# Max subtraction and residual rows moved from TensorE to VectorE, bias as bf16 rows, and a new order of steps, in a three-stage decoder layer

**Trace summary.** One profiled execution on the slowest core, in us unless ns is written; L12 is line 12 of the kernel. 1 busy time (PEld: TensorE's weight loads), 2 busy tenths in 40 slices (PEclk: granted clock), 3 DMA queues, 4 the chain that ended last, 5 costly groups with the idle time before them and its releaser, 6 DMA issues. The chain is left out here.

```text
span 1096.2 us, 36623 instructions
## 1 busy us (share of the span) xinstructions
PE 899.0 (82%) x12310; PEld 669.6 (61%) x12311; DVE 830.0 (76%) x2211; ACT 609.9 (56%) x1325; POOL 652.6 (60%) x773
## 2 busy tenths in 40 slices
PE   3767889999999899889977875299999999999700
PEld 2545556666666575556654543188888888888600
DVE  5757788988998988798875444477878787878665
ACT  1331556665656565556555554166666666666445
POOL 0685565878788878687886344434444444444543
PEclk9888999999999999899999765599999999999955
DMA  9052121222212121212122100412222221121176
GB/s 273 17 126 48 28 49 38 55 51 55 60 46 62 48 55 46 50 45 50 41 53 50 27 21 20 94 53 59 58 58 60 58 58 58 58 58 58 37 240 222
DMA packets 145587, 72.44 MB, mean 66 GB/s; under 512 B 75072, under 2 KB 134848, under 8 KB 145472
## 3 DMA queue, kind: packets, MB, share of 16 engines
q1 hardware_dynamic: 125072, 40.79, 16.0%
q0 software_dynamic: 8704, 17.97, 5.0%
q10 hardware_dynamic: 11696, 12.08, 3.6%
HBM read 42.34 MB, written 28.48 MB: 65 GB/s over the span
## 5 line engine op out<-in xcount | busy, mean ns | idle before, releaser
L1532 POOL TENSOR_TENSOR prod_ev<-e_sb,q_v 128x512 f32<-128x512 f32 x256 | 294.3, 1179 | 55.0 <-ACT e_sb L877 27.9
L1134 DVE TENSOR_TENSOR prod_qk<-q_v,QKV 128x2048 f32<-128x2048 f32 x64 | 146.0, 2282 | 38.6 <-ACT q_v L869 38.6
L1588 POOL DMA_INDIRECT token_halves<-w_new,tok_i x144 | 140.9, 979 | 38.2 <-issue 32.4
L1556 POOL DMA_INDIRECT routed_rows<-xe,pos x128 | 128.0, 1000 | 36.5 <-issue 36.5
L923 ACT ACTIVATE q<-XT,tab 128x256 f32<-128x256 f32 x256 | 96.8, 488 | 70.6 <-PE XT L628 70.6
L1434 DVE TENSOR_TENSOR prod_ev<-prod_qk,prod_ev 128x1024 f16<-128x1024 f32 x72 | 88.2, 1225 | 55.8 <-issue 28.6
L1032 ACT ACTIVATE prod_qk<-QKV,silu_scale 128x512 f32<-128x512 f32 x144 | 95.4, 686 | 58.6 <-PE QKV L777 57.4
L777 PE MATMUL QKV<-k_t,w_hl 128*128 128x256 f16 x864 | 118.5, 274 | 0.1
L777 PE MATMUL ST<-k_t,w_hl 128*128 128x256 f16 x864 | 118.4, 274 | 0.0
L1216 DVE TENSOR_TENSOR sm<-ST,tab 128x1024 f32<-128x1024 f32 x64 | 78.1, 1221 | 46.2 <-PE ST L646 46.2
L1460 DVE SCALAR_TENSOR_TENSOR prod_qk<-ST,hid_scale,prod_qk 128x512 f32<-128x512 f32 x144 | 102.5, 744 | 9.7 <-ACT prod_qk L1032 9.5
(11 more groups left out here) (164 smaller groups left out, 1909.8 us busy)
## 6 DMA issues: line engine op xcount, KB each, us to landing
w_new<-routed_rows SPq DMA_DIRECT2D x72, 130.0 KB
prod_ev<-token_halves SPq DMA_DIRECT2D x16, 512.0 KB, 5.0
x_sb<-x SPq DMA_DIRECT2D x32, 128.0 KB, 2.4
x_res<-x SPq DMA_DIRECT2D x128, 32.0 KB
head_rows<-o_n SPq DMA_DIRECT2D x32, 128.0 KB, 2.0
o_t<-head_rows SPq DMA_DIRECT2D x64, 64.0 KB
ctx_sb<-ctx SPq DMA_DIRECT2D x32, 128.0 KB, 2.2
out<-prod_qk ACTq DMA_DIRECT2D x16, 256.0 KB, 4.2
```

Source lines behind the costliest of these rows:

```text
L1134: eng.tensor_tensor(prod_qk[:, u, :, :].rearrange("p d (i j) -> p d i j", j=NH), q.unsqueeze(3).to_broadcast([P, HD, NH, NH]), k.unsqueeze ...
L1532: ins = eng.tensor_tensor(prod_ev[:, u, q, :, :, 0:HD], e_sb[:, it.slot(2), u, 64 * q:64 * q + 64].rearrange("p (i j) -> p j i", j=4).unsq ...
L1556: eng.indirect_dma_start(out=xs, out_offset=bass.IndirectOffsetOnAxis(ap=pos[:, r, 2 * u + k:2 * u + k + 1], axis=0), in_=xe[:, r, u, k, : ...
L1588: eng.indirect_dma_start(out=halves, out_offset=bass.IndirectOffsetOnAxis(ap=tok_i[:, s, u:u + 1], axis=0), in_=yw[:, s, u, :], in_offset= ...
```

**Timings so far.**

| What | Before |
|---|---|
| Time, median of 3 runs | 1096.24 us (1091.43 to 1101.25) |
| Profiled execution: its time, its span | 1098.17 us, 1096.2 us |
| TensorE busy | 899.0 us (82% of the span) |
| VectorE busy | 830.0 us (76%) |
| GpSimd busy | 652.6 us (60%) |
| ScalarE busy | 609.9 us (56%) |
| Experts (stage B), about 715 to 1015 us | TensorE 295.8 of 300 us |

**Reference program.**

```python
x = _layernorm(x + _L0_attn_ref(x, L0_attn_Wq, L0_attn_Wk, L0_attn_Wv, L0_attn_Wo, L0_attn_bo), axis=-1)
x = _layernorm(x + _L0_xattn_ref(x, ctx_1024, ctx_1024), axis=-1)
x = _layernorm(x + _L0_ffn_ref(x, L0_ffn_gate, L0_ffn_experts_w1, L0_ffn_experts_w2, L0_ffn_experts_w3), axis=-1)

def _L0_attn_ref(x, Wq, Wk, Wv, Wo, bo):
    N, S, D = x.shape
    H = 16
    hd = D // H
    q = (x @ Wq.T).reshape(N, S, H, hd).transpose(0, 2, 1, 3)
    k = (x @ Wk.T).reshape(N, S, H, hd).transpose(0, 2, 1, 3)
    v = (x @ Wv.T).reshape(N, S, H, hd).transpose(0, 2, 1, 3)
    att = jnp.einsum('nqhd,nkhd->nhqk', q, k)
    att = jax.nn.softmax(att / jnp.sqrt(jnp.asarray(hd, x.dtype)), axis=3)
    out = jnp.einsum('nhqk,nkhd->nqhd', att, v).reshape(N, S, D)
    return out @ Wo.T + bo
```

**Modification.** VectorE now subtracts the row maximum from the scores in PSUM; TensorE did it with a matmul by a negative identity. VectorE adds the residual rows while it reads the projected rows from PSUM; TensorE added them with matmuls by the identity, and ScalarE copied the sum. The bias goes in as three bf16 parts that one bf16 matmul adds, where an f32 matmul was. VectorE computes the variance plus epsilon and the negated mean, and GpSimd multiplies that mean by the factor of the norm; before, GpSimd added epsilon and VectorE did the product. ScalarE now takes both gate weights as exponentials (two more activations) and copies the row ids, in place of VectorE and GpSimd. The order of operations in a step is new on all engines, and the pipeline is one step deeper.

```diff
-        "minus": -np.eye(P),
...
-    PE_LAGS, ACT_LAGS, DVE_LAGS, POOL_LAGS, SP_LAGS = 12, 12, 13, 10, 9
-    CTX_LAG, HEADS_LAG = 9, 8
+    PE_LAGS, ACT_LAGS, DVE_LAGS, POOL_LAGS, SP_LAGS = 13, 13, 14, 11, 9
+    CTX_LAG, HEADS_LAG = 9, 7
...
-        bo_sb = sb("bo_sb", [2 * P])
+        bo_sb, bo_rest, bo_rows = sb("bo_sb", [2 * P]), sb("bo_rest", [2, 2 * P]), sb("bo_rows", [2 * P])
+        bo_part, bo_bf = sb("bo_part", [2, 2 * P], BF16), sb("bo_bf", [2 * P], BF16)
...
-            def subtract_max(it):
-
-                wait(it, m_ready)
-                eng.matmul(SC[:, :].rearrange("p (i j) -> p i j", j=4), minus, m_sb[:, :].unsqueeze(2).to_broadcast([P, P, 4]),
-                           start=False, stop=True, skip_group_check=True).then_inc(sub_done, 1)
 
...
             def residual(it):
 
                 wait_ring(it, y_in, per=96)
-                wait_last(it, n_duo, (res1_ready, 1), (x2t_ready, 5))
-                eng.matmul(Y, const("first"), bo_sb[:, :], start=True, stop=False, skip_group_check=True)
+                wait_last(it, n_duo, (x2t_ready, 6))
+                wait_last(it, n_duo, (res1_ready, 1))
+                eng.matmul(Y, ones_bf[:, :], bo_bf[:, :], start=True, stop=False, skip_group_check=True)
                 for b in range(2):
 
                     for u in range(2):
-                        eng.matmul(Y[S * u:S * u + S, P * b:P * b + P],
+                        mm = eng.matmul(Y[S * u:S * u + S, P * b:P * b + P],
                                    o_t[:, it.slot(RING), u, 4 * b:4 * b + 4, :].rearrange("p g h -> p (g h)"),
-                                   wo_sb[:, :], start=False, stop=False, skip_group_check=True)
-                    mm = eng.matmul(Y[:, P * b:P * b + P], ident, x_res[:, it.slot(RING), b, :], start=False, stop=True,
-                                    skip_group_check=True)
+                                   wo_sb[:, :], start=False, stop=True, skip_group_check=True)
                 mm.then_inc(y_done, 1)
 
...
             def step(at):
                 spread_max(at)
-                if it := at(7):
-                    residual(it)
-                if it := at(10):
-                    ret_values(it)
                 if it := at(2):
                     scores(it, 0)
+                if it := at(4):
+                    sums(it, 0)
+                if it := at(10):
+                    before_ret_scores(it, 1)
+                if it := at(9):
+                    keys_across(it)
+                if it := at(10):
+                    ret_scores(it, 1)
+                if it := at(12):
+                    gates(it)
+                if it := at(2):
                     scores(it, 1)
                 if it := at(9):
                     queries_across(it)
                 if it := at(10):
+                    ret_values(it)
+                if it := at(2):
+                    half_over(it)
+                if it := at(0):
+                    tokens_across(it)
+                if it := at(11):
+                    rows_across(it)
+                if it := at(2):
+                    quarter_over(it)
+                if it := at(13):
+                    ranks(it)
+                if it := at(10):
                     own_heads(it)
-                if it := at(1):
-                    project(it)
                 if it := at(4):
-                    sums(it, 0)
+                    sums(it, 1)
+                if it := at(6):
+                    residual(it)
                 if it := at(9):
                     before_ret_scores(it, 0)
-                if it := at(11):
-                    rows_across(it)
+                if it := at(0):
+                    project(it)
                 if it := at(9):
                     ret_scores(it, 0)
-                if it := at(11):
-                    gates(it)
-                if it := at(0):
-                    tokens_across(it)
-                if it := at(12):
-                    ranks(it)
-                if it := at(2):
-                    half_over(it)
-                if it := at(4):
-                    sums(it, 1)
-                if it := at(8):
-                    keys_across(it)
-                if it := at(9):
-                    before_ret_scores(it, 1)
-                if it := at(2):
-                    quarter_over(it)
-                if it := at(9):
-                    ret_scores(it, 1)
-                if it := at(2):
-                    subtract_max(it)
 
...
+            def row_ids(it):
+
+                wait(it, w1_ready)
+                eng.copy(xe[:, it.slot(RING), :, :, P + 1],
+                                const("ids")[:, bass.ds(it.number() * 4, 4)].rearrange("p (u k) -> p u k", k=2)
+                                ).then_inc(id_ready, 1)
...
-            def residual(it):
-
-                wait(it, y_done)
-                wait(it, x1_ready, 2)
-                wait(it, stat1_ready, 2)
-                wait_last(it, n_duo, (x2t_done, 4), (y_done, 0))
-                eng.copy(res1[:, it.slot(2), :, :].rearrange("p u c -> p (u c)"), Y).then_inc(res1_ready, 1)
...
+            eng.wait_ge(small_in, 16 * 4)
+            link(eng.tensor_copy(bo_part[:, 0, :], bo_sb[:, :]))
+            link(eng.tensor_tensor(bo_rest[:, 0, :], bo_sb[:, :], bo_part[:, 0, :], ALU.subtract))
...
+            eng.tensor_copy(bo_bf[:, :], bo_rows[:, :]).then_inc(consts_ready, 1)
...
+            def subtract_max(it):
+
+                wait(it, m_ready)
+                sc = SC[:, :].rearrange("p (i j) -> p i j", j=4)
+                eng.tensor_tensor(sc, sc, m_sb[:, :].unsqueeze(2).to_broadcast([P, P, 4]), ALU.subtract).then_inc(sub_ready, 1)
 
...
+            def residual(it):
+
+                wait(it, y_done)
+                wait(it, x1_ready, 2)
+                wait(it, stat1_ready, 2)
+                wait_last(it, n_duo, (y_done, 0), (x2t_done, 5))
+                eng.tensor_tensor(res1[:, it.slot(2), :, :], Y.rearrange("p (b c) -> p b c", b=2),
+                                  x_res[:, it.slot(RING), :, :], ALU.add).then_inc(res1_ready, 1)
...
-            def norm_shift(c, d):
+            def variances(c, d):
 
                 slot = norm_slot(c, d)
-                wait_norms(c, d, rs_ready)
                 if c:
-                    wait(c, x1_ready, 2)
+                    wait(c, mv1_ready)
                 if d:
-                    wait(d, x2_ready, 2)
-                eng.scalar_tensor_tensor(out=nb[:, slot, :, :], in0=mv[:, slot, :, :, 0], scalar=-1.0, in1=rs[:, slot, :, :],
-                                         op0=ALU.mult, op1=ALU.mult).then_inc(nb_ready, 1)
+                    wait(d, mv2_ready)
+                wait_norms(c, d, nb_ready, 2)
+                eng.tensor_scalar(nm[:, slot, :, :], mv[:, slot, :, :, 0], -1.0, None, ALU.mult)
+                eng.tensor_scalar(ve[:, slot, :, :], mv[:, slot, :, :, 1], EPS, None, ALU.add).then_inc(ve_ready, 1)
 
             def mask(it, u):
 
...
             def step(at):
+                if it := at(1):
+                    products(it, 0)
+                if it := at(9):
+                    queries_by_cos(it)
+                    queries_by_sin(it)
+                if it := at(10):
+                    mask(it, 1)
+                if it := at(13):
+                    gate_weights(it)
+                if it := at(12):
+                    logits(it)
+                if it := at(2):
+                    score_max(it)
+                if it := at(12):
+                    top_values(it)
+                if it := at(14):
+                    counts(it)
+                if it := at(12):
+                    top_places(it)
+                if it := at(7):
+                    spread(it, res1, stat1, res1_ready, stat1_ready, mv1_ready)
+                    moments(it, 0, stat1, stat1_ready, mv1_ready)
+                if it := at(2):
+                    max_of_two(it)
                 if it := at(12):
                     one_hot(it)
+                if it := at(1):
+                    products(it, 1)
                 if it := at(13):
+                    places(it)
                     chosen_places(it)
-                if it := at(8):
-                    keys_by_cos(it)
-                if it := at(5):
-                    divide(it)
-                if it := at(8):
-                    spread(it, res1, stat1, res1_ready, stat1_ready, mv1_ready)
-                if it := at(13):
-                    counts(it)
                     positions(it)
-                if it := at(2):
-                    score_max(it)
-                if it := at(8):
-                    moments(it, 0, stat1, stat1_ready, mv1_ready)
                 if it := at(10):
                     second_residual(it)
                     spread(it, res2, stat2, res2_ready, stat2_ready, mv2_ready)
+                if it := at(8):
+                    keys_by_cos(it)
+                    keys_by_sin(it)
+                if it := at(10):
```

(167 more changed lines are left out.)

57 lines of the change are left out of this document (18 added, 39 removed).

**Effect.** Change in run time: +9.7%.

The changed kernel takes 1201.88 us (median of 10 runs, 1197.88 to 1205.31) where the kernel before takes 1097.39 us (median of 10). The ratio is 1.0965, with a 95% interval from 1.0927 to 1.1004: 104 us slower.

The account below looks back on a forecast made before the run. The pace was to pass from TensorE to VectorE, with a step of 16.8 us: 29 us gained over 32 steps, some 6 us given back in draining, about 1072 us, between 1036 and 1108 us 8 times in 10.

Parts of the forecast that it names:

- near 15.8 us: Filled part of stage A: VectorE's step, about 15.5 us before, comes out near 15.8 us and sets the pace.
- about a microsecond of waits: Filled part of stage A: waits added to VectorE's 15.8 us, making a step of 16.8 us.
- the strongest way to the other side: VectorE's all-SBUF operations held up by GpSimd: step 18 us or more, about 1115 us; slower by over 1%, chance 0.22.
- The max subtraction: VectorE gains a subtraction over 512 columns in PSUM, 0.68 us; TensorE loses 1.13 us a step.
- the residual add: VectorE gains an add like the other residual's, 0.41 us; TensorE loses the residual rows, 1.04 us a step.
- the two variance operations: VectorE's small variance operations, included in its step near 15.8 us without a size of their own.
- 14.4 was forecast: Filled part of stage A: TensorE's step falls from about 16.6 to about 14.4 us, bias left out.
- 16.8 was forecast: Filled part of stage A: a step after the change takes 16.8 us, with about a microsecond of waits.
- The forecast's step before the change: Filled part of stage A: 15 or 16 steps in 275 us, about 17.7 us each.
- the draining of the extra pipeline step: End of the pipeline: the extra step gives back some 6 us, as an estimate.
- the 29 us of the forecast: Stage A: 0.9 us gained in each of 32 steps, 29 us.

Follow-up runs that it names:

- the three with the old order: The kernel before, 1097.39 us; it with both query tables in PSUM and the query products one place earlier, 1112.95 us; it with gaps between GpSimd's products, 1094.22 us.

**Why the prediction was wrong.**

**The main cause.** The prediction said 1072 us; the kernel took 1201.88 us. In the new order VectorE's sine product of the queries (`xq_b`, the query rows times a table) starts just as GpSimd begins a run of six products without a pause, and it waits until the run is over: it took 7.5 to 7.6 us in nine of twelve steps of the filled part of stage A, 5.85 us on average, for an operation that takes 0.41 us alone. With a short semaphore gap after three of every four of GpSimd's products, and nothing else changed, the kernel took 1098.5 us: 103 of the 104 us are gone once the run is broken up. With both tables of the query products in PSUM, so that each product reads only one operand from SBUF, it took 1119.7 us; with the cosine table alone in PSUM it took 1197.6 us. So the wait hangs on the second SBUF operand of that one product.

The Trainium skill, page "SBUF — State Buffer", section "Who interferes with whom", says that a VectorE instruction with two SBUF inputs contends with a GpSimd instruction that reads SBUF, and that with one SBUF input, outside VectorE's two-port modes, it does not. The trace agrees: 0.41 us with the table in PSUM, in the midst of GpSimd's products, and 7.47 us with it in SBUF.

**Why the step loses more than the wait.** With the gaps the step is 6.7 us shorter (17.3 in place of 24.0 us), though the sine product itself is only 4.6 us shorter (1214 in place of 5847 ns on average). In the changed kernel the two engines take turns. While GpSimd multiplies, VectorE is held; when GpSimd is done, it needs the variances that VectorE computes far down in its order, and idles 7.9 us a step (94.8 us in 12 steps; with the gaps 0.7 us, 11.2 in 16). TensorE waits for the queries in between, and its granted clock falls: its busy time is 17.0 us a step (194.3 us of 275) where it is 14.8 with the gaps (235.0 of 275), at almost the same work. No run separates the two effects. Granted clock in four stretches around the wait, in the changed kernel:

```profile
core 0: us, PE busy (x) PEld busy (x) DVE busy (x) ACT busy (x) POOL busy (x), PEclk, DMA share, GB/s
399.00:403.00 4.00, 4.00 (x52) 2.27 (x43) 4.00 (x3) 2.31 (x9) 3.51 (x5) 1.00 0.36 56
403.00:409.00 6.00, 0.14 (x5) 0.04 (x1) 6.00 (x2) 1.24 (x4) 5.84 (x7) 0.84 0.32 77
409.00:413.00 4.00, 4.00 (x41) 3.29 (x41) 2.98 (x18) 0.22 (x2) 1.75 (x2) 0.50 0.10 33
413.00:416.00 3.00, 3.00 (x52) 2.79 (x56) 2.26 (x4) 2.39 (x6) 0.00 (x0) 0.85 0.00 0
```

After 6 us in which TensorE was all but idle (0.14 us busy), its clock is at half, the 1.2 GHz level, for the next 4 us, and over the 275 us the first transposes of the queries take 432 ns each on average, where they took 300 before.

**The step that failed.** The prediction put VectorE at "near 15.8 us" a step, with about a microsecond of waits; measured, VectorE was busy 21.1 us a step (241.59 us of 275), and a step took 24.0 us. The sum started from VectorE's busy time before and so carried over the wait that the query products had there (1.1 us in the cosine product, 1.2 in the sine product) as if it were their price, though it belongs to the place in the order. The prediction named the hold-up by GpSimd as the strongest way to the other side, and gave it 18 us a step and 1115 us. The direction was right; the size was not. It reckoned with one more pair of products held up as long as the cosine product had been, 1.1 us each. It did not read from the diff which run they would meet: GpSimd's new order has six products in a row right after the scatter of the first half, where two stood before, and the wait grows with that run (2.98 us beside two products that took 2.30 us, 7.47 us beside six that took 6.74).

**What was right, and what was luck.** The max subtraction took 0.70 us where 0.68 was estimated, the residual add 0.41 us as estimated; the two variance operations, put at nothing, took 0.34 us together. With both the gaps and the tables in PSUM, TensorE's busy time was 237.43 of 275 us, that is 14.6 us a step where 14.4 was forecast. That a step took 16.9 us there, where 16.8 was forecast, is in part luck: VectorE was busy 14.5 us of it (236.56 of 275 us), not 15.8, so neither engine's work fills the step, and over 2 us of it are waits where the forecast had one. The forecast's step before the change, 17.7 us, was half a microsecond short of the measured 18.2, and its sum, 1096 - 29 + 6, gives 1073 and not 1072; neither matters beside 104 us.

**The terms left out.** Outside the filled part, the prediction counted only the draining of the extra pipeline step, 6 us. Both ends of stage A cost more than that. First and last query product (`xq_b`) and the first expert matmul of stage B, in us of the profiled executions:

| Kernel | first `xq_b` | last `xq_b` | first expert matmul |
|---|---|---|---|
| before | 112.7 | 657.3 | 707.8 |
| changed | 130.3 | 756.0 | 816.6 |
| changed, with gaps | 130.9 | 648.4 | 708.3 |
| changed, with gaps and tables | 130.6 | 640.5 | 700.5 |

The rows behind the first three, from the views of one tile and of one line (count, shortest, median and longest in ns, first and last start in us):

```profile
L1198 DVE TENSOR_TENSOR xq_b<-x,tab x32: 410/414/3097, 112.7 to 657.3; 128x256 f32<-128x256 f32 x32
```

```profile
L1217 DVE TENSOR_TENSOR xq_b<-x,tab x32: 410/898/7631, 130.3 to 756.0; 128x256 f32<-128x256 f32 x32
```

```profile
L1218 DVE TENSOR_TENSOR xq_b<-x,tab x32: 410/426/2075, 130.9 to 648.4; 128x256 f32<-128x256 f32 x32
```

With gaps, the way from the first to the last query product is 27 us shorter than before (517.5 against 544.6 us), close to the 29 us of the forecast. But it begins 18 us later, and it ends 9 us farther ahead of stage B (59.9 against 50.5 us). The sum is nothing: 1098.5 us, 0.5% slower than before.

At the beginning, 4.1 of the 18 us are the new preparation of the bias rows: the first matmul waited for a transfer before and now waits for VectorE's last bias row, `bo_bf`. First matmul of the kernel before, then of the changed kernel with gaps:

```profile
7.13 0.66 PE L536 MATMUL XT<-tab,x_sb 128*128 128x128 f32 x2 [7.13 <-DMA x_sb<-x]
```

```profile
11.28 0.66 PE L536 MATMUL XT<-tab,x_sb 128*128 128x128 f32 x2 [11.28 <-DVE bo_bf L1076]
```

The other 14 us build up while the pipeline fills. The queries come one step later in it, but that this is the reason is not shown: the first product of the keys (`xk_a`), which stays 8 steps behind, also starts 18.7 us later (118.7 against 100.0 us).

At the end, the way from the last query product to GpSimd's last scatter is only 1.7 us longer (44.7 against 43.0 us). The other 7.7 us lie between that scatter (693.1 us, before 700.3) and the first expert matmul. There VectorE works out the tables that tell stage B which rows to fetch. It is the same chain of small instructions in both kernels, but from its first copy (`pad_i`) to its last (`tile_exp`) it takes 23.7 us with the gaps (679.4 to 703.1 us) and took 12.0 us before (684.1 to 696.1 us), because VectorE idles for half a microsecond to a microsecond between many of them:

```profile
696.14 0.18 DVE L1423 CAST tile_exp<-xk_a 1x72 int32<-1x72 f32 x1
```

```profile
703.10 0.19 DVE L1435 CAST tile_exp<-xk_a 1x72 int32<-1x72 f32 x1
```

Before, the fetch of the first routed rows began 3.3 us after the start of the last scatter (703.6 us); with the gaps it begins 0.8 us after the tables are done (704.1 us). All five kernels with the new order take 22 to 24 us for this chain, the three with the old order 12. Why VectorE idles there is not shown.

So even without the long wait the change brings no time; only with the tables in PSUM too does it come out about 1% faster, at 1084.7 us.

**What to carry to other kernels.**

When VectorE and GpSimd both work from SBUF, read from the new order which VectorE operations with two SBUF operands will meet which run of GpSimd instructions; price the wait by the length of the run, not by what the same operation cost in its old place. A hold-up is taken away by moving one operand to PSUM or by breaking up the run (here semaphore waits after three of every four products cost GpSimd 0.6 us in a run of six and saved 103 us), but look which operation is next in line. A new order also has to be judged at both ends of the pipeline: look what the first matmul waits for, and what the next stage's first fetch waits for. Here 18 us at the beginning and 9 at the end used up the 27 us that the steps had gained.

**What the runs showed of the hardware that was not expected.**

A VectorE product waited not for one GpSimd instruction but for a whole run of six without a pause: 7.47 us beside 6.74 us. The Trainium skill's page "SBUF — State Buffer", section "SBUF: two separate sides", says that whichever of the two starts first gets the shared pair of ports for the whole instruction, and that the other is blocked. One instruction of GpSimd took 1.17 us here, and the product's recorded start (401.44 us) even lies ahead of the run's (401.88 us), so for runs without a pause the measured wait goes beyond what the page says, and the measurement decides. A gap made by a semaphore let the product in after the first one, in 1.84 us.

A small operation can wait as well: with both query tables in PSUM, a comparison of 16 columns that took 172 ns before stood in the midst of the run and took up to 3348 ns. Nor is a run closed to all: in the kernel before, `nb`, four columns from two SBUF operands, took between 152 and 4179 ns, with a median of 414, and more than once stood in the midst of a run of six (0.38 us at 354.19 us, in a run from 351.14 to 357.9 us). What decides whether a small operation gets in was not tried.
